# Stage2's edge loop with a lookahead of two groups instead of three, and six row buffers instead of eight

## The chip, the core and the metric

One Trainium2 chip, one of its cores. A core has TensorE (PE, matrix products into the accumulator memory PSUM), VectorE (DVE), ScalarE (ACT), GpSimd (POOL, which issues the gathers here) and SyncE (SP, which issues the other DMAs). They run beside each other and wait for each other by semaphores. The metric is the device time of one execution in microseconds (us).

## The reference

A graph network of two layers over 6250 nodes with 256 channels; 100,000 edges and a loop at each node. The part that the change touches is, of the second layer, the sums over edges of the graph attention (8 heads of 32 channels) and the products of keys and values of the linear attention (8 heads of 64):

```python
a_src = jnp.einsum('nhc,hc->nh', h, att_src)      # h = x @ W, per node and head
a_dst = jnp.einsum('nhc,hc->nh', h, att_dst)
e = a_src[src] + a_dst[dst]
e = jnp.where(e > 0, e, NEG_SLOPE * e)
m = jax.ops.segment_max(e, dst, num_segments=N)
ex = jnp.exp(e - m[dst])
denom = jax.ops.segment_sum(ex, dst, num_segments=N)
alpha = ex / (denom[dst] + 1e-16)
msg = h[src] * alpha[:, :, None]
out = jax.ops.segment_sum(msg, dst, num_segments=N)
...
k = _inst_norm(k)                                  # of x @ w_qkv, 8 heads
v = _inst_norm(v)
dots = jnp.einsum('bhnd,bhne->bhde', k, v)
```

## The kernel before

The program runs in stages: sorting of the edges by destination, Stage1 (first layer), the table of the second layer, Stage2, a finish, the router with Stage3. Only Stage2 is changed. Its work has two strands.

**Edges.** They are sorted into windows of 128 destination nodes and cut into 880 tiles of 128 edges; four tiles are a group q, so there are 220 groups. For a group:

- GpSimd (`pool`, L2134) issues four gathers from the table `tab1` in DRAM; each brings 128 rows of 264 numbers (features and source score) into the buffer `rows[q % ROWS]`. It waits (s_sum) until the group ROWS earlier has been summed.
- SyncE loads the destinations (`bc`), ScalarE turns them into a transposed one-hot matrix (`turned`: `far`, `hott`; L2212, L2216), and VectorE makes the plain one-hot (`one_hot`, `hotb`, L2282) that ScalarE widens to float32 (`whole_hot`, L2225).
- TensorE's `scores(q)` (L2152) are four small products that bring the destination score to each edge, into `pad`. There is one `pad`, and `scores` waits (s_zd) until VectorE has reduced the one before.
- VectorE's `exponents(q)` has three instructions: the reduction of `pad` into `zd` (L2293), `z` = zd + source score out of `rows` (L2297, it waits for the gathers), and `d` (L2303). ScalarE's `weight(q)` (L2234, L2235) takes the exponential into `wps`, of which there is one, and so waits for message(q-1).
- VectorE's `message(q)` (L2311) multiplies the rows by the weight, in place. `rows` lies in the store all_XT, so this instruction reads "all_XT<-all_XT,st_wps".
- TensorE's `sums(q, us)` (L2165) multiply rows by the one-hot, one product for each tile, into four banks `po`; they wait for message(q) and for a free bank. A float32 product is two matmul instructions. VectorE's `add` (L2320) adds each bank to `gat_sum`.

**Keys.** The 49 blocks of 128 nodes have one key block for four groups, n = q // 4, b = q % 4. TensorE's `keys` (L2175) multiplies features (`xtb`, loaded by SyncE in `features`) by 1024 columns of weights in two halves, each of two products, into the one bank `pkv`. ScalarE's `keys_taken` (L2244, L2245; b = 1 and 3) copies and squares each half. VectorE's `spread_of_keys` (L2324, b = 0), `variance` (L2329, L2330, b = 1) and `weigh_values` (L2334, L2339, b = 2) and ScalarE's `root` (L2249, b = 2) norm the block before, and `outer` (L2183, b = 3) adds its product to `pacc`.

The order on each engine is written out by hand; each engine works strictly by its own list, except for the waits. One pass over q is called an iteration here. In iteration q TensorE has sums(q) of tiles 0 and 1, scores(q+3), a piece of keys, sums(q) of tiles 2 and 3; VectorE has exponents(q+3), one_hot(q+5), add 0 and 1, message(q+2), add 2 and 3, key work. After q = 195 there are no keys, and after iteration 198 no key work on VectorE. At the start of its loop VectorE multiplies all of `gat_sum` in one instruction (L2372).

Stage3, the router's edge loop over 268 groups, is not changed. Its list on TensorE is sums(q), scores(q+2), and its VectorE list is exponents(q+2), ..., message(q+1); its reduction is L2892.

Of the kernel before, what the change touches and what calls it, by code (L numbers as in the profile page):

```python
# [15 lines left out]
P = 128  # L16
N = 6250
D = 256
C = D // P
W = -(-N // P)  # L20
NP = W * P
# [581 lines left out]
class Prelude:  # L603
# [6 lines left out]
    ROWS = 6  # L610
# [1400 lines left out]
class Stage2:  # L2011
# [3 lines left out]

    ROWS = 8
    HOTB = 4
    HOTT = 3  # L2020
    BCB = 6
    HOTF = 4
    XTB = 2
    BANKS = 4
    GROUPS = GSLOTS // GROUP
    KV = 2 * HEADS * HC1
# [14 lines left out]
    def __init__(self, f, nc, R):  # L2041
        self.nc, self.R = nc, R
        self.wkv = self.weights(R)
        at = C * self.KV
        self.rows = self.store(R, at, self.ROWS * GROUP * GROW).rearrange("p (b u d) -> p b u d", b=self.ROWS, u=GROUP)
        at += self.ROWS * GROUP * GROW
        self.kc = self.store(R, at, 2 * self.KV).rearrange("p (k n) -> p k n", k=2)
        at += 2 * self.KV
        assert at <= C * NP
        self.xtb = f.sb("xtb", [P, self.XTB, C, P])  # L2050
        self.sq = f.sb("sq", [P, self.KV])
        self.hotb = f.sb("hotb", [P, self.HOTB, P, GROUP], BF16)
        self.bc = f.sb("bc", [P, self.BCB, GROUP * P], BF16)
        self.pcol = f.sb("pcol", [P, 2])
        self.far = f.sb("far", [P, 2, GROUP * P], BF16)
        self.count = f.sb("count", [P, P, GROUP], BF16)
        self.hott = f.sb("hott", [P, self.HOTT, GROUP, P], BF16)
        self.hot = f.sb("hot", [P, self.HOTF, GROUP, P])
        self.adl = f.sb("adl", [P, W, PARTS, 2 * GH], BF16)
        self.zd = f.sb("zd", [P, GROUP, 2 * GH])  # L2060
        self.z = f.sb("z", [P, 2, GROUP, 2, GH])
        self.lm = f.sb("lm", [P, W, GH])
        self.d = f.sb("d", [P, 2, GROUP, GH])
        self.z0 = f.sb("z0", [P, W, GH])
        self.ssum = f.sb("ssum", [P, 2, HEADS])
        self.var = f.sb("var", [P, HEADS])
        self.std = f.sb("std", [P, HEADS])
        self.rs = f.sb("rs", [P, HEADS])
        self.po = f.ps("po", [P, self.BANKS, 512])
        self.pkv = f.ps("pkv", [P, 512])  # L2070
        self.pacc = f.ps("pacc", [P, 512])
        self.pad = f.ps("pad", [P, GROUP, PARTS, 2 * GH])
        self.wps = f.ps("wps", [P, GROUP, GH])
        self.zero = f.sb("zero", [P, 512], BF16)
        self.s_st, self.s_count, self.s_lm, self.s_d0, self.s_e0, self.s_a0, self.s_zero = (
            f.sem(n) for n in ("st", "count", "lm", "d0", "e0", "a0", "zero"))
        self.s_rows = [f.sem(f"rows{b}") for b in range(self.ROWS)]
        self.s_bc = [f.sem(f"bc{b}") for b in range(self.BCB)]
        self.s_hot, self.s_tt, self.s_hb, self.s_ad, self.s_z, self.s_d, self.s_ex, self.s_msg = (
            f.sem(n) for n in ("hot", "tt", "hb", "ad", "z", "d", "ex", "msg"))  # L2080
        self.s_zd, self.s_far, self.s_col = (f.sem(n) for n in ("zd", "far", "col"))
        self.s_sum, self.s_acc = f.sem("sum"), f.sem("acc")
        self.s_xt = [f.sem(f"xt{k}") for k in range(self.XTB)]
        self.s_kvp, self.s_kc, self.s_sq, self.s_red, self.s_var, self.s_std, self.s_rs, self.s_k1, self.s_kv = (
            f.sem(n) for n in ("kvp", "kc", "sq", "red", "var", "std", "rs", "k1", "kv"))
# [53 lines left out]
    def tensor(self, t):  # L2139
        R = self.R  # L2140

        def scores(q):
            if q >= self.GROUPS:
                return
            ws = self.windows(ENG.PE, q)
            t.wait_ge(self.s_tt, q + 1)
            if q == 0:
                t.wait_ge(self.s_lm, 1)
            else:
                t.wait_ge(self.s_zd, q)  # L2150
            for u in range(GROUP):
                mm = t.matmul(self.pad[:, u].rearrange("p k h -> p (k h)"), self.hott[:, q % self.HOTT, u],  # L2152
                              self.adl[:, bass.ds(ws[u], 1), :, :].rearrange("p a k h -> p (a k h)"),
                              start=(u == 0), stop=False, skip_group_check=True)
            mm.then_inc(self.s_ad, 1)
# [9 lines left out]
                t.matmul(self.po[:, m % self.BANKS, 0:GROW], self.hot[:, q % self.HOTF, u], self.rows[:, q % self.ROWS, u, :],  # L2165
                         start=True, stop=True).then_inc(self.s_sum, 1)

        def keys(n, b):
            half, c = divmod(b, C)
            if b == 0:  # L2170
                t.wait_ge(self.s_xt[n % self.XTB], 16 * (n // self.XTB + 1))
            if c == 0 and 2 * n + half:
                t.wait_ge(self.s_sq, 2 * n + half)
                t.wait_ge(self.s_kc, 2 * n + half)
            mm = t.matmul(self.pkv[:, :], self.xtb[:, n % self.XTB, c],  # L2175
                          self.wkv[:, c, half * 512:(half + 1) * 512], start=(c == 0), stop=(c == C - 1))
            if c == C - 1:
                mm.then_inc(self.s_kvp, 1)

        def outer(n):  # L2180
            t.wait_ge(self.s_k1, n + 1)
# [7 lines left out]
        t.matmul(self.pacc[:, :], self.zero[:, 0:P], self.zero[:, :], start=True, stop=False, skip_group_check=True)  # L2189
        scores(0)  # L2190
        scores(1)
        scores(2)
        for q in range(self.GROUPS):
            n, b = divmod(q, 4)
            sums(q, (0, 1))
            scores(q + 3)
            if n < W:
                keys(n, b)
            sums(q, (2, 3))
            if b == 3 and 1 <= n <= W:  # L2200
                outer(n - 1)
# [3 lines left out]
    def scalar(self, a):  # L2205
# [22 lines left out]
        def weight(q):  # L2228
            if q >= self.GROUPS:
                return  # L2230
            a.wait_ge(self.s_d, q + 1)
            if q:
                a.wait_ge(self.s_msg, q)
            a.activation(self.wps[:, :, :], self.d[:, q % 2], ACT.Exp).then_inc(self.s_ex, 1)  # L2234
            a.activation(self.rows[:, q % self.ROWS, :, self.FEAT:GROW], self.d[:, q % 2], ACT.Exp).then_inc(self.s_ex, 1)  # L2235
# [20 lines left out]
        a.activation(R.gat[:, :, self.FEAT:GROW], self.z0[:, :, :], ACT.Exp).then_inc(self.s_e0, 1)  # L2256
        weight(0)
        weight(1)
        turned(3)
        weight(2)  # L2260
        for q in range(self.GROUPS):
            n, b = divmod(q, 4)
            turned(q + 4)
            if b == 2 and 1 <= n <= W:
                root(n - 1)
            weight(q + 3)
            whole_hot(q + 3)
            if b in (1, 3) and n < W:
                keys_taken(n, b // 2)
# [3 lines left out]
    def vector(self, v):  # L2273
# [91 lines left out]
        exponents(0)  # L2365
        exponents(1)
        message(0)
        exponents(2)
        message(1)
        v.wait_ge(self.s_e0, 1)  # L2370
        a4 = R.gat[:, :, 0:self.FEAT].rearrange("p t (h c) -> p t h c", h=GH)
        st.then(v.tensor_tensor(a4, a4, R.gat[:, :, self.FEAT:GROW].unsqueeze(3).to_broadcast([P, W, GH, GC]), ALU.mult))  # L2372
# [1 line left out]
        for q in range(self.GROUPS):  # L2374
            n, b = divmod(q, 4)
            ws = self.windows(ENG.DVE, q)
            exponents(q + 3)
            one_hot(q + 5)
            add(q, ws, (0, 1))
            message(q + 2)  # L2380
            add(q, ws, (2, 3))
            if b == 0 and 1 <= n <= W:
                spread_of_keys(n - 1)
            if b == 1 and 1 <= n <= W:
                variance(n - 1)
            if b == 2 and 1 <= n <= W:
                weigh_values(n - 1)
# [838 lines left out]
```

## Time and profile before

| | us |
|---|---|
| runs, median (lowest to highest) | 4882.52 (4882.08 to 4886.01) |
| profiled execution, its own time | 4886.75 |
| profiled execution, span first to last instruction | 4885.0 |
| busy in the span: TensorE | 3889.8 |
| VectorE | 3247.1 |
| GpSimd | 2809.3 |
| ScalarE | 1995.4 |
| stretch before Stage2 | 0 to 2046 |
| Stage2 | 2046 to 3192 |
| finish, router and Stage3 | 3192 to 4885 |

The profile is of one execution. "Busy" is time in which an engine runs an instruction; shares of it are means over stages with different limits. A timeline row gives start, duration, engine, line, operation, output<-inputs and, in square brackets, how long the engine sat idle before it and what ended that. "issue" is idle time with no releaser that the profile shows. PEld is TensorE's weight load, beside its matmuls. The granted clock of TensorE is given as a share of 2.4 GHz.

### The profile page before, as it was taken

What the parts mean: (1) busy time and instruction counts of PE and PEld (TensorE: products, weight loads), DVE (VectorE), ACT (ScalarE), POOL (GpSimd) and SP (SyncE); (2) the same over time, 40 slices, a digit from 0 to 9 for tenths busy, and PEclk for the clock granted to TensorE, in tenths of its full rate; (3) what the DMA queues carried; (4) which work ended last, traced back from release to release, by engine and by line L of the source; (5) the groups of instructions that cost most, each with busy time, mean ns of one, the idle gap of its engine ahead of it and who ended that gap; (6) DMA issues with size and microseconds to landing.
All of it is one profiled execution on the core that took longest, in us unless ns stands there. A gap on an engine that the chain in (4) does not pass through costs nothing. (4 is left out here: it accounts for less than half of the span.)

```text
span 4885.0 us, 70134 instructions
## 1 busy us (share of the span) xinstructions
PE 3889.8 (80%) x18800; PEld 2541.1 (52%) x18802; DVE 3247.1 (66%) x10145; ACT 1995.4 (41%) x3703; POOL 2809.3 (58%) x2922
## 2 busy tenths in 40 slices
PE   7478789999999899577777777765278888888886
PEld 6344456666666566445555545435145555555544
DVE  7667275644645454688888888875566666666666
ACT  4122222232322323456666666502144444444443
POOL 0355476656655410277777777700777777777763
PEclk9999899999999999888888888885589989888888
DMA  1232321211111100445555555520211111111110
GB/s 59 54 88 61 101 46 34 43 38 32 42 29 38 26 11 0 148 130 140 139 140 140 140 140 144 130 64 10 43 9 18 14 13 13 13 13 13 13 13 15
DMA packets 237408, 287.86 MB, mean 59 GB/s; under 512 B 73047, under 2 KB 192245, under 8 KB 237037
## 3 DMA queue, kind: packets, MB, share of 16 engines
q0 software_dynamic: 105328, 175.77, 17.0%
q1 hardware_dynamic: 131708, 107.76, 7.3%
q8 instruction: 157, 2.57, 0.2%
q14 instruction: 215, 1.75, 0.1%
HBM read 253.72 MB, written 29.59 MB: 58 GB/s over the span
## 5 line engine op out<-in xcount | busy, mean ns | idle before, releaser
L2711 POOL DMA_INDIRECT st_rows<-tabr,router_rsrc x1072 | 1023.5, 955 | 392.4 <-issue 314.8
L1392 POOL DMA_INDIRECT st_rows<-tab,graph_gsrc x748 | 741.3, 991 | 500.1 <-PE st_pe L1415 299.2
L2134 POOL DMA_INDIRECT all_XT<-tab,graph_gsrc x880 | 858.6, 976 | 272.2 <-issue 246.1
L2165 PE MATMUL st_po<-all_XT,st_hot 128*128 128x264 f32 x1760 | 554.4, 453 | 100.1 <-DVE gat_sum L2320 98.8
L1645 ACT ACTIVATE st_h<-st_ph,st_shift,st_scale 128x448 f32<-128x448 f32 x448 | 324.0, 723 | 757.8 <-PE st_ph L1503 757.8
L2165 PEld LDWEIGHTS st_po<-all_XT,st_hot 128*128 128x128 f32 x1760 | 373.4, 223 | 329.7 <-issue 220.9
L2777 PE MATMUL st_py<-st_w,st_hid 128*128 128x256 f32 x1568 | 453.0, 440 | 0.5 <-ACT st_hid L2827 0.5
L2320 DVE TENSOR_TENSOR gat_sum<-gat_sum,st_po 128x264 f32 x880 | 375.4, 427 | 114.5 <-DVE gat_sum L2320 80.6
L1732 DVE TENSOR_TENSOR gcn_acc<-gcn_acc,st_pe 128x65 f32 x748 | 166.5, 223 | 381.5 <-PE st_pe L1415 290.3
L2765 PE MATMUL st_px<-all_XT,st_w 128*128 128x512 f32 (+1 forms) x832 | 410.2, 642 | 3.7 <-ACT st_hid L2827 3.7
L2175 PE MATMUL st_pkv<-all_XT,st_xtb 128*128 128x512 f32 x392 | 260.7, 752 | 173.3 <-ACT st_sq L2245 173.3
L1516 PE MATMUL st_po<-all_XT,st_h 128*128 128x256 f32 x1568 | 366.7, 385 | 13.5 <-DVE all_X L1822 10.0
L1503 PE MATMUL st_ph<-st_h,all_XT 128*128 128x448 f32 x896 | 363.3, 557 | 3.3 <-ACT st_h L1645 3.3
L1503 PE MATMUL st_ph<-st_xt,all_XT 128*128 128x448 f32 x896 | 361.8, 559 | 0.0
L2777 PEld LDWEIGHTS st_py<-st_w,st_hid 128*128 128x128 f32 x1568 | 321.5, 215 | 52.3 <-ACT st_hid L2827 0.6
L1516 PEld LDWEIGHTS st_po<-all_XT,st_h 128*128 128x128 f32 x1568 | 292.8, 192 | 67.2 <-issue 14.0
L2928 DVE TENSOR_TENSOR router_racc<-router_racc,st_po 128x60 f32 x1072 | 230.1, 215 | 120.1 <-DVE router_racc L2928 5.0
L2809 ACT ACTIVATE st_hott<-st_ptt 128x512 bf16<-128x512 bf16 x268 | 158.9, 593 | 305.1 <-PE st_ptt L2726 304.8
L2311 DVE TENSOR_TENSOR all_XT<-all_XT,st_wps 128x1024 f32<-128x1024 f32 x220 | 267.1, 1214 | 0.0
L2750 PE MATMUL st_po<-st_part,st_hotb 128*128 128x60 bf16 x1072 | 85.6, 204 | 226.4 <-DVE st_part L2919 225.5
L1822 DVE SCALAR_TENSOR_TENSOR all_X<-st_po,st_gate,all_X 128x256 f32 x392 | 168.4, 478 | 141.6 <-PE st_po L1516 127.8
L1503 PEld LDWEIGHTS st_ph<-st_xt,all_XT 128*128 128x128 f32 x896 | 172.1, 197 | 158.0 <-issue 136.4
(483 smaller groups left out, 6972.2 us busy)
## 6 DMA issues: line engine op xcount, KB each, us to landing
st_bc<-drow SPq DMA_DIRECT2D x220, 128.0 KB
st_rows<-tabr,router_rsrc POOLq DMA_INDIRECT x1072
all_XT<-tab,graph_gsrc POOLq DMA_INDIRECT x880
xtd<-tab_xt SPq DMA_DIRECT2D x98, 128.0 KB, 2.2
st_rows<-tab,graph_gsrc POOLq DMA_INDIRECT x748
tab<-gat_sum SPq DMA_DIRECT2D x7, 924.0 KB
all_XT<-xtd SPq DMA_DIRECT2D x49, 128.0 KB
st_xm<-xtd SPq DMA_DIRECT2D x49, 128.0 KB
```

The lines of the kernel that those rows point to most:

```text
L1392: g.indirect_dma_start(self.rows[:, b, u, :], None, self.R.tab0, bass.IndirectOffsetOnAxis(self.R.gsrc[:, t:t + 1], 0)).then_inc(self.s_ro ...
L1503: mm = t.matmul(self.ph[:, m % 3, 0:HALF], (self.w1, self.w2)[l][:, e, i, fb * P:(fb + 1) * P], src[:, i, h * HALF:(h + 1) * HALF], start= ...
L1516: mm = t.matmul(self.po[:, q % 2, j - 2 * k, :], self.h2[:, i, j * P:(j + 1) * P], self.wo[:, e, i, :], start=(i == 0), stop=(i == C - 1))
L1645: a.activation((self.h1, self.h2)[l][:, fb, h * HALF:(h + 1) * HALF], self.ph[:, m % 3, 0:HALF], ACT.Relu, bias=self.shift[:, l, i:i + 1], ...
L2134: g.indirect_dma_start(self.rows[:, b, u, :], None, self.R.tab1, bass.IndirectOffsetOnAxis(self.R.gsrc[:, t:t + 1], 0)).then_inc(self.s_ro ...
L2165: t.matmul(self.po[:, m % self.BANKS, 0:GROW], self.hot[:, q % self.HOTF, u], self.rows[:, q % self.ROWS, u, :], start=True, stop=True).th ...
L2175: mm = t.matmul(self.pkv[:, :], self.xtb[:, n % self.XTB, c], self.wkv[:, c, half * 512:(half + 1) * 512], start=(c == 0), stop=(c == C - 1))
L2311: v.tensor_tensor(m, m, self.wps[:, :, :].unsqueeze(3).to_broadcast([P, GROUP, GH, GC]), ALU.mult)\
L2320: v.tensor_tensor(aw, aw, self.po[:, (GROUP * q + u) % self.BANKS, 0:GROW], ALU.add).then_inc(self.s_acc, 1)
L2711: g.indirect_dma_start(self.rows[:, b, u, :], None, self.R.tabr, bass.IndirectOffsetOnAxis(self.R.rsrc[:, t:t + 1], 0)).then_inc(self.s_ro ...
L2765: mm = t.matmul(self.px[:, i, 0:n * P], self.w1[:, e, c, fb * P:(fb + 1) * P], R.XT[:, c, r * P:(r + n) * P], start=(c == 0), stop=(c == C ...
L2777: t.matmul(self.py[:, m % 2, 0:D], self.hid[:, (E1 * u + e) % 2, fb, j * P:(j + 1) * P], self.w2[:, e, fb, :], start=(fb == 0), stop=False)
```

## The change

The number of groups by which scores, exponents and message run ahead of sums goes from 3, 3, 2 to 2, 2, 1, and `turned` and `weight` likewise. `keys` does a whole half (two products) in b = 0 and b = 2, where it did one product in each group. ROWS falls from 8 to 6, XTB rises from 2 to 3, and `xtb` moves into the store.

```diff
--- before.py
+++ after.py
@@ -2015,12 +2015,12 @@
 
 
 
-    ROWS = 8
+    ROWS = 6
     HOTB = 4
     HOTT = 3
     BCB = 6
     HOTF = 4
-    XTB = 2
+    XTB = 3
     BANKS = 4
     GROUPS = GSLOTS // GROUP
     KV = 2 * HEADS * HC1
@@ -2046,8 +2046,8 @@
         at += self.ROWS * GROUP * GROW
         self.kc = self.store(R, at, 2 * self.KV).rearrange("p (k n) -> p k n", k=2)
         at += 2 * self.KV
-        assert at <= C * NP
-        self.xtb = f.sb("xtb", [P, self.XTB, C, P])
+        self.xtb = self.store(R, at, self.XTB * C * P).rearrange("p (k c t) -> p k c t", k=self.XTB, c=C)
+        assert at + self.XTB * C * P <= C * NP
         self.sq = f.sb("sq", [P, self.KV])
         self.hotb = f.sb("hotb", [P, self.HOTB, P, GROUP], BF16)
         self.bc = f.sb("bc", [P, self.BCB, GROUP * P], BF16)
@@ -2165,17 +2165,16 @@
                 t.matmul(self.po[:, m % self.BANKS, 0:GROW], self.hot[:, q % self.HOTF, u], self.rows[:, q % self.ROWS, u, :],
                          start=True, stop=True).then_inc(self.s_sum, 1)
 
-        def keys(n, b):
-            half, c = divmod(b, C)
-            if b == 0:
+        def keys(n, half):
+            if half == 0:
                 t.wait_ge(self.s_xt[n % self.XTB], 16 * (n // self.XTB + 1))
-            if c == 0 and 2 * n + half:
+            if 2 * n + half:
                 t.wait_ge(self.s_sq, 2 * n + half)
                 t.wait_ge(self.s_kc, 2 * n + half)
-            mm = t.matmul(self.pkv[:, :], self.xtb[:, n % self.XTB, c],
-                          self.wkv[:, c, half * 512:(half + 1) * 512], start=(c == 0), stop=(c == C - 1))
-            if c == C - 1:
-                mm.then_inc(self.s_kvp, 1)
+            for c in range(C):
+                mm = t.matmul(self.pkv[:, :], self.xtb[:, n % self.XTB, c],
+                              self.wkv[:, c, half * 512:(half + 1) * 512], start=(c == 0), stop=(c == C - 1))
+            mm.then_inc(self.s_kvp, 1)
 
         def outer(n):
             t.wait_ge(self.s_k1, n + 1)
@@ -2189,13 +2188,12 @@
         t.matmul(self.pacc[:, :], self.zero[:, 0:P], self.zero[:, :], start=True, stop=False, skip_group_check=True)
         scores(0)
         scores(1)
-        scores(2)
         for q in range(self.GROUPS):
             n, b = divmod(q, 4)
             sums(q, (0, 1))
-            scores(q + 3)
-            if n < W:
-                keys(n, b)
+            scores(q + 2)
+            if b in (0, 2) and n < W:
+                keys(n, b // 2)
             sums(q, (2, 3))
             if b == 3 and 1 <= n <= W:
                 outer(n - 1)
@@ -2256,14 +2254,12 @@
         a.activation(R.gat[:, :, self.FEAT:GROW], self.z0[:, :, :], ACT.Exp).then_inc(self.s_e0, 1)
         weight(0)
         weight(1)
-        turned(3)
-        weight(2)
         for q in range(self.GROUPS):
             n, b = divmod(q, 4)
-            turned(q + 4)
+            turned(q + 3)
             if b == 2 and 1 <= n <= W:
                 root(n - 1)
-            weight(q + 3)
+            weight(q + 2)
             whole_hot(q + 3)
             if b in (1, 3) and n < W:
                 keys_taken(n, b // 2)
@@ -2365,8 +2361,6 @@
         exponents(0)
         exponents(1)
         message(0)
-        exponents(2)
-        message(1)
         v.wait_ge(self.s_e0, 1)
         a4 = R.gat[:, :, 0:self.FEAT].rearrange("p t (h c) -> p t h c", h=GH)
         st.then(v.tensor_tensor(a4, a4, R.gat[:, :, self.FEAT:GROW].unsqueeze(3).to_broadcast([P, W, GH, GC]), ALU.mult))
@@ -2374,10 +2368,10 @@
         for q in range(self.GROUPS):
             n, b = divmod(q, 4)
             ws = self.windows(ENG.DVE, q)
-            exponents(q + 3)
+            exponents(q + 2)
             one_hot(q + 5)
             add(q, ws, (0, 1))
-            message(q + 2)
+            message(q + 1)
             add(q, ws, (2, 3))
             if b == 0 and 1 <= n <= W:
                 spread_of_keys(n - 1)
```

TensorE, from the first group of Stage2 on; its four score products with the waits of the first (st_zd before, under the name st1_nd), sums with the wait for message and hot in the first of each group. Before:

```order
L2165 MATMUL st_po<-all_XT,st_hot 128x264 [waits tab0_xd4,st1_hf]
L2165 MATMUL st_po<-all_XT,st_hot 128x264
L2089 TENSOR_LOAD graph_gwin
L2152 ISA [waits st1_nd,tab0_xd3]
L2152 MATMUL st_pad<-st_adl,st_hott 128x48
...
L2175 MATMUL st_pkv<-all_XT,st_xtb 128x512 [waits st1_var]
L2165 MATMUL st_po<-all_XT,st_hot 128x264 x2
L2165 MATMUL st_po<-all_XT,st_hot 128x264 [waits st1_mv,tab0_xd4,st1_hf]
L2165 MATMUL st_po<-all_XT,st_hot 128x264 [waits st1_mv]
L2089 TENSOR_LOAD graph_gwin
```

After the change:

```order
L2165 MATMUL st_po<-all_XT,st_hot 128x264 [waits tab0_xd2,st1_sa]
L2165 MATMUL st_po<-all_XT,st_hot 128x264
L2089 TENSOR_LOAD graph_gwin
L2152 ISA [waits st1_x,tab0_xd1]
L2152 MATMUL st_pad<-st_adl,st_hott 128x48
...
L2175 MATMUL st_pkv<-all_XT 128x512 [waits st1_bs]
L2175 MATMUL st_pkv<-all_XT 128x512
L2165 MATMUL st_po<-all_XT,st_hot 128x264 x2
L2165 MATMUL st_po<-all_XT,st_hot 128x264 [waits st1_hr,tab0_xd2,st1_sa]
L2165 MATMUL st_po<-all_XT,st_hot 128x264 [waits st1_hr]
L2089 TENSOR_LOAD graph_gwin
```

What moved: the two key products stand together, and scores follow the same two sums as before, but they are those of q+2 and not q+3; the sums ahead of them wait for a message that is one iteration nearer.

VectorE, from the stage's first exponents to iteration 0. Before:

```order
L2311 TENSOR_TENSOR all_XT<-all_XT,st_wps 128x4x256 [waits st1_x]
L2293 TENSOR_REDUCE st_zd<-st_pad 128x64 [waits tab0_xd6,tab0_xd5]
L2297 TENSOR_TENSOR st_z<-st_zd,all_XT 128x64 [waits deg_counted,st1_nd]
L2303 SCALAR_TENSOR_TENSOR st_d<-st_z 128x32 [waits st1_x,tab0_xd6]
L2311 TENSOR_TENSOR all_XT<-all_XT,st_wps 128x4x256 [waits st1_x]
L2372 TENSOR_TENSOR gat_sum<-gat_sum 128x49x256 [waits deg_loaded]
L2282 TENSOR_TENSOR st_hotb<-st_count,graph_gdst 128x512 [waits tab0_xd4,cst_made]
L2089 TENSOR_LOAD graph_gwin
L2293 TENSOR_REDUCE st_zd<-st_pad 128x64 [waits tab0_xd6,tab0_xd5]
L2297 TENSOR_TENSOR st_z<-st_zd,all_XT 128x64 [waits deg_summed,st1_nd]
```

After the change:

```order
L2307 TENSOR_TENSOR all_XT<-all_XT,st_wps 128x4x256 [waits tab0_xd6]
L2366 TENSOR_TENSOR gat_sum<-gat_sum 128x49x256 [waits deg_loaded]
L2278 TENSOR_TENSOR st_hotb<-st_count,graph_gdst 128x512 [waits tab0_xd2,cst_made]
L2089 TENSOR_LOAD graph_gwin
L2289 TENSOR_REDUCE st_zd<-st_pad 128x64 [waits tab0_xd4,tab0_xd3]
L2293 TENSOR_TENSOR st_z<-st_zd,all_XT 128x64 [waits deg_counted,st1_x]
```

What moved: the third exponents and the second message (L2311, now L2307) no longer stand ahead of the multiplication of gat_sum (L2372, now L2366); the exponents inside the loop are of group 2 in iteration 0, no longer of group 3.

## Rows read from the trace of the kernel before

**Rows 1.** Busy us of each engine, instructions, clock, DMA share, GB/s; Stage2.
```profile
2046.00:3192.00 1146.00, 854.73 (x3424) 551.01 (x3425) 965.64 (x2246) 726.45 (x1445) 858.62 (x880) 0.84 0.49 136
```

**Rows 2.** GpSimd's gathers, L2134: ns min/median/max; who waited: us, times.
```profile
L2134 POOL DMA_INDIRECT all_XT<-tab,graph_gsrc x880: 942/946/13395, 2047.3 to 3172.8; - x176
...
  DVE st_z L2297: 9.2, 6
```

**Rows 3.** Waits in Stage2, 2046 to 3192 us: total us, times, longest.
```profile
PE st_pkv L2175 <- ACT st_sq L2245: 173.3, 97, 2.0
...
DVE st_zd L2293 <- PE st_pad L2152: 14.9, 41, 0.6
```

**Rows 4.** Timeline: start us, us, instruction, idle before; one key block, VectorE, then TensorE.
```profile
2601.60 0.35 DVE L2293 TENSOR_REDUCE st_zd<-st_pad 128x64 f32<-128x192 f32 x1
...
2603.77 1.21 DVE L2311 TENSOR_TENSOR all_XT<-all_XT,st_wps 128x1024 f32<-128x1024 f32 x1
...
2606.56 0.36 DVE L2293 TENSOR_REDUCE st_zd<-st_pad 128x64 f32<-128x192 f32 x1 [0.31 <-issue]
...
2608.63 1.21 DVE L2311 TENSOR_TENSOR all_XT<-all_XT,st_wps 128x1024 f32<-128x1024 f32 x1
2610.10 0.43 DVE L2320 TENSOR_TENSOR gat_sum<-gat_sum,st_po 128x264 f32 x1 [0.25 <-PE st_po L2165]
2610.98 0.43 DVE L2320 TENSOR_TENSOR gat_sum<-gat_sum,st_po 128x264 f32 x1 [0.45 <-PE st_po L2165]
...
2612.64 0.36 DVE L2293 TENSOR_REDUCE st_zd<-st_pad 128x64 f32<-128x192 f32 x1 [0.39 <-PE st_pad L2152]
...
2614.72 1.21 DVE L2311 TENSOR_TENSOR all_XT<-all_XT,st_wps 128x1024 f32<-128x1024 f32 x1
...
2616.98 0.36 DVE L2293 TENSOR_REDUCE st_zd<-st_pad 128x64 f32<-128x192 f32 x1
...
2622.29 0.35 DVE L2293 TENSOR_REDUCE st_zd<-st_pad 128x64 f32<-128x192 f32 x1
...
2607.00 2.08 PE L2175 MATMUL st_pkv<-all_XT,st_xtb 128*128 128x512 f32 x2 [1.76 <-ACT st_sq L2245]
2608.86 3.64 PE L2165 MATMUL st_po<-all_XT,st_hot 128*128 128x264 f32 x8
2612.34 0.26 PE L2152 MATMUL st_pad<-st_adl,st_hott 128*128 x4
2612.45 1.10 PE L2175 MATMUL st_pkv<-all_XT,st_xtb 128*128 128x512 f32 x2
```

**Rows 5.** Timeline of the part without key work; VectorE, TensorE.
```profile
3104.40 0.23 DVE L2297 TENSOR_TENSOR st_z<-st_zd,all_XT 128x64 f32<-128x64 f32 x1
...
3136.40 0.43 DVE L2320 TENSOR_TENSOR gat_sum<-gat_sum,st_po 128x264 f32 x1 [0.21 <-DVE gat_sum L2320]
...
3136.88 0.30 PEld L2165 LDWEIGHTS st_po<-all_XT,st_hot 128*128 128x128 f32 x2 [0.28 <-DVE gat_sum L2320]
...
3137.47 0.60 PE L2152 MATMUL st_pad<-st_adl,st_hott 128*128 x4
...
3178.44 0.23 DVE L2297 TENSOR_TENSOR st_z<-st_zd,all_XT 128x64 f32<-128x64 f32 x1
```

**Rows 6.** Timeline of the stage's start, and its last gather; VectorE, GpSimd.
```profile
2067.23 13.22 DVE L2372 TENSOR_TENSOR gat_sum<-gat_sum 128x12544 f32<-128x12544 f32 x1
...
2083.20 0.23 DVE L2297 TENSOR_TENSOR st_z<-st_zd,all_XT 128x64 f32<-128x64 f32 x1 [1.89 <-DMA all_XT<-tab,graph_gsrc]
...
2088.20 0.23 DVE L2297 TENSOR_TENSOR st_z<-st_zd,all_XT 128x64 f32<-128x64 f32 x1 [0.70 <-DMA all_XT<-tab,graph_gsrc]
...
2067.87 13.39 POOL L2134 DMA_INDIRECT all_XT<-tab,graph_gsrc  x1 [0.30 <-issue]
...
3172.78 0.95 POOL L2134 DMA_INDIRECT all_XT<-tab,graph_gsrc  x1 [0.30 <-issue]
```

**Rows 7.** Waits of VectorE after 3300 us, Stage3: total us, times, longest.
```profile
DVE st_zd L2892 <- PE st_pad L2739: 204.5, 194, 3.5
```

## The prediction

> **What bounds the kernel now.** The change touches one stage, the graph-attention loop (Stage2). I read four views in this order. First the busy time by stage [rows 1]: the stage runs from 2046 to 3192 us, VectorE is busy for 965.64 of its 1146 us, GpSimd 858.62, TensorE 854.73 at a mean clock of 0.84. No engine is full, so the answer lies in waits. Second, GpSimd's gathers [rows 2]: 880 of them, median 946 ns, and VectorE's z waited for landed rows only 9.2 us in all. From the end of the 13.39 us gather (the sixteenth) to the last one at 3172.78 there are 863 steps in 1091.2 us [rows 6], 1.264 us each, 5.06 us a group: the gather queue never pauses, and is a floor of 20.23 us for four groups. Third, the waits [rows 3]: VectorE's reduction of the scores (zd) waited for TensorE 14.9 us in all, 41 times of 220, and TensorE's key product waited 173.3 us for ScalarE's square. Fourth, VectorE's timeline: from z of iteration 0 at 2083.20 to z of iteration 199 at 3104.40 [rows 5, 6] it takes 1021.2 us, 5.13 us an iteration, 20.53 us for four (one key block). This is longer than the floor, and z is not waiting for rows: in the key part the loop of VectorE, TensorE and ScalarE is the bound. Behind it, without key work, 17 iterations take 74.04 us (z at 3104.40 and 3178.44) [rows 5], 4.355 each, faster than the gathers, and VectorE catches up.
>
> **The loop in single steps** [rows 4]. Iterations b = 0 to 3 of a key block differ by their key work on VectorE. Starts of zd: 2601.60 (b=1), 2606.56 (b=2), 2612.64 (b=3), 2616.98 (b=0), 2622.29. In b=2 three waits for TensorE stand: the third add begins 2610.10 where message start + 1.13 gives 2609.76 (0.34), the fourth 0.24 later than the usual 0.64 spacing, zd 0.39. Without them b=2 is 5.11 us, and the four are 4.96 + 5.11 + 4.34 + 5.31 = 19.72 us. From the end of message to the next zd VectorE has this much of its own work: b=3 1.05 us (2614.72 + 1.21 to 2616.98), b=1 1.58 (2603.77 + 1.21 to 2606.56), b=2 1.83, b=0 over 2 us, an iteration without key work 1.05.
>
> **Part 1: lookahead 3 to 2.** Before, the order is: sums of q, then scores of q+3, and message(q) was two VectorE iterations back, so sums(q) need only a free bank. Now message(q) is the one of the iteration just ending, and scores(q+2) stand behind sums(q) on TensorE. So VectorE's next zd waits for a chain that begins at message's end: semaphore, two sums, four score matmuls. Its price c at full clock [rows 5]: an add ends at 3136.83 and the weight load it released starts at 3136.88 (0.05); that sum and the register work take until the scores at 3137.47 (0.59), which last 0.60; the other sum is about 0.54; zd starts 0.04 after the scores. c = 0.05 + 0.54 + 0.59 + 0.60 + 0.04 = 1.82 us. If the scores ran as in a backlog, 0.26 us (the row at 2612.34) [rows 4], c would be 1.48. I take 1.82, since TensorE comes out of a wait here, as in the row it is from. New stall: b=3 0.77, b=1 0.24, b=2 and b=0 none (their reductions and products on VectorE cover it). Cycle at full clock: 19.72 + 1.01 = 20.73, against 20.53 now: +0.2 us.
>
> Stage 3 has this very order (sums(q), scores(q+2), message(q+1) in the iteration before), and there zd waits for scores 194 times in 268 groups, 204.5 us, 1.05 us each [rows 7], where Stage2 has 41 in 220, 14.9 us. That is why I trust the chain.
>
> **Part 2: keys in halves.** Four matmul instructions now stand together, after the scores of b=0 and b=2, instead of two in every group; work is the same. In b=1 and b=3 nothing changes but that TensorE is free. At full clock the four take 2.2 us (2 × 1.10) and the first sum behind them 0.54 + about 0.2: 2.94 us after zd starts, and VectorE's third add comes 3.20 us after (2606.56 to 2609.76). It is covered, by 0.26 us. The 173.3 us that TensorE waits for ScalarE's square will largely go, as TensorE reaches keys later; it was worth only the b=2 waits already taken out above (0.97).
>
> **Part 3: the clock.** In every key block now the clock is halved about once: the keys at 2607.00 last 2.08 us and those at 2612.45 1.10; the eight sum instructions between them last 3.64, 1.82 for two sums [rows 4]. Ahead of them TensorE had waited 1.76 us for the square. It costs little now, since scores are a group ahead. After the change the same slow stretch is on the chain: two sums take 1.82 instead of 1.18 (+0.64), the keys 2 × 1.86 = 3.72, the first sum result 1.24 after them (2608.86 to 2610.10): 4.96 against 3.20, a stall of 1.76. Together 2.4 us for each block in which it falls there. TensorE will be idle in b=1 in one piece of some 2.4 us (message ends 2.04 + 3.28 us after the one before, of which the chain and two more sums fill 1.82 + 1.1), so I don't expect the slow stretch to vanish. Ends: in no block (20.73 us) or in every one (23.1 us). I take one block in four, because the idle time is no more than now and work stands denser in b=0 and b=2: 20.73 + 0.6 = 21.33. Over 199 / 4 = 49.75 blocks: 0.80 × 49.75 = +40 us.
>
> **Part 4: the rest.** Tail without keys: zd of iterations 199 to 217, 19 of them, each + 0.77 and a quarter of 0.64: 0.93 × 19 = +18. The loop is then 5.2 us, just over the gathers' 5.06. Start: z of group 4 is bound by gathers at 2088.20 both ways; it stood in iteration 1 and now stands in iteration 2, so the loop is one iteration (5.0 us) further: -5. The ring of 8 row buffers becomes 6: a gather round is released by sums(q) some 3.9 us after zd of iteration q, takes 5.06 and lands 1.9 us later (last of group 3 ends 2081.26, z 2083.20), and is wanted four iterations (20 us) on: 9 us to spare, nothing. The third xtb buffer loads features earlier, nothing waited for them: nothing. One scores, exponents and turned less ahead of the loop is in the start term.
>
> Sum: 40 + 18 - 5 = +53 us on the profiled execution's 4886.75 us gives 4939.8; the median of the timed runs is 4882.52, so 4935.
>
> One step leans on a rule. The 13.22 us multiplication of the sums (L2372) and a gather of 13.39 us run side by side [rows 6]. The Trainium skill, "SBUF — State Buffer", section "SBUF: two separate sides", says that a VectorE operation with two SBUF inputs and a GpSimd operation that reads SBUF exclude each other for the whole instruction. The trace agrees as far as 13.22 beside 13.39 can. The change starts this multiplication earlier, ahead of the exponents of group 2 and message(1). By the rule it then holds up a gather of group 2 instead, the rest queue behind as now, and the start term is 5.0; if that gather had been slow by itself, group 3 would have landed by the multiplication's end, and the term would be 5.0 + 1.89 = 6.9.
>
> **Rivals.** (A) Slow clock in every block: 49.75 × 2.6 + 19 × 1.41 - 5 = +151, 5033 us. For it: it does fall in every block now. Against: with another block length it need not fall at the same place.
> (B) The chain is covered (scores 0.26 us, clock full): blocks 19.72 + 0.43 = 20.15, under the gathers' 20.23, so they are the bound, and the end hangs on the last landing, 3172.78 + 0.95 + 1.94 = 3175.7. Now z of the last group starts at 3178.44, 2.8 us later, and one round of four adds (0.64 each, 2.6) fewer stands behind it after the change: about -5 us, 4878 us. Against it stands stage 3.
> (C) Faster: as B, and gathers speed up too. The mean gather is 976 ns, the median 946; over 880 that is 26 us, of which 12.4 are the one blocked gather. -5 - 14 = -19, 4864 us; it decides only if the loop falls under 20.0 us, that is if c is under about 1.3 us. VectorE's operations are the same in number, so I see no reason for shorter gathers.
> (D) Ring of six too short: it bites only if landing takes over 11 us where 1.9 is seen; each us beyond that is 1/6 us a group, 37 us in all: 4972 us.
>
> **Chances.** Forecast (4900 with no slow block, to 4990 with over half of them) 0.61; A and all beyond 4990 0.14; B 0.15; C 0.05; D 0.05. A difference under 0.2% (9.8 us) can't be told from none. Faster 0.05 (C), same 0.15 (B), slower 0.80. Range for eight in ten: 4886 to 5005; the forecast's own is 4900 to 4990.
>
> **What would show it.** Right: VectorE zd waiting for TensorE st_pad well over a hundred times in the stage, 0.7 us or more in iterations b=0 and in the tail, 5.1 to 5.3 us an iteration there; TensorE's sums waiting for the message product; its wait for the square mostly gone; gathers with gaps at the starts of groups. The time between gathers' first and last start some 50 us longer. Wrong: zd waits as rare as now (B), or z waiting for gathers (D). The clock in the stage under 0.75 would be A.

## The result: slower by 2.8%, and the profile after

The changed kernel takes 5021.92 us (median of 8 runs, 5015.46 to 5031.68), the kernel before 4885.12 in the same session (8 runs): ratio 1.0283, interval 1.0271 to 1.0294, 137 us. The forecast was 4935 with a range of 4886 to 5005. The sign was right, the size was not, and the time is over the upper end of the range, in the region of rival A.

By stage, 128 us of it lie in Stage2. Stretch, busy us of TensorE, its weight loads, VectorE, ScalarE, GpSimd, then granted clock, DMA share, GB/s:

```profile
2046.00:3320.00 1274.00, 912.70 (x3409) 577.25 (x3409) 964.97 (x2233) 726.43 (x1443) 850.52 (x880) 0.80 0.47 122
```

VectorE's work is what it was in [rows 1] (964.97 against 965.64 us), the clock went from 0.84 to 0.80, and the stage is 128 us longer. The last 4 us lie behind the stage. Three rows of VectorE's timeline (start, duration, instruction) serve as milestones of the loop: z in iterations 1, 199 and 216.

```profile
2082.47 0.23 DVE L2293 TENSOR_TENSOR st_z<-st_zd,all_XT 128x64 f32<-128x64 f32 x1
...
3225.32 0.23 DVE L2293 TENSOR_TENSOR st_z<-st_zd,all_XT 128x64 f32<-128x64 f32 x1
...
3312.54 0.23 DVE L2293 TENSOR_TENSOR st_z<-st_zd,all_XT 128x64 f32<-128x64 f32 x1
```

Iteration 1 begins at 2082.47 where it began at 2088.20 [rows 6]: -5.7. Iterations 1 to 199 take 1142.85 us, 5.772 each, against (3104.40 - 2088.20) / 198 = 5.132 before [rows 5, 6]: +126.7. The 17 iterations of the tail from there to z of iteration 216 take 87.22 us, 5.131 each, against 74.04, 4.355 each: +13.2. From that z to the end of the span it is 1704.5 us against 1706.6: -2.1. Together that is the 132 us between the spans (4885.0 and 5017.0). So the key part has nearly all of it, 2.56 us for each block of four iterations.

Waits of the stage (total us, times, longest), TensorE, then VectorE, then GpSimd; the last row is VectorE's in the kernel before:

```profile
PE st_po L2165 <- DVE all_XT L2307: 294.5, 127, 12.9
PE st_pkv L2175 <- ACT st_sq L2243: 54.8, 79, 0.8
...
DVE gat_sum L2316 <- PE st_po L2165: 134.0, 112, 2.2
...
DVE st_zd L2289 <- PE st_pad L2152: 59.0, 93, 1.4
...
POOL all_XT L2134 <- PE st_po L2165: 165.3, 90, 2.9
...
DVE gat_sum L2320 <- PE st_po L2165: 32.7, 100, 0.8
```

TensorE now waits for the message (L2307) 294.5 us. Its wait for the square fell from 173.3 to 54.8. VectorE's zd waits 59.0 us where it waited 14.9 [rows 3]. But the largest new wait on VectorE is another one: its adds wait 134.0 us for the sums, up to 2.2 at a time, where they waited 32.7 and at most 0.8. One steady key block, VectorE:

```profile
2700.84 1.21 DVE L2307 TENSOR_TENSOR all_XT<-all_XT,st_wps 128x1024 f32<-128x1024 f32 x1
...
2703.41 0.36 DVE L2289 TENSOR_REDUCE st_zd<-st_pad 128x64 f32<-128x192 f32 x1 [0.38 <-PE st_pad L2152]
...
2705.49 1.22 DVE L2307 TENSOR_TENSOR all_XT<-all_XT,st_wps 128x1024 f32<-128x1024 f32 x1
2708.90 0.43 DVE L2316 TENSOR_TENSOR gat_sum<-gat_sum,st_po 128x264 f32 x1 [2.20 <-PE st_po L2165]
2709.78 0.43 DVE L2316 TENSOR_TENSOR gat_sum<-gat_sum,st_po 128x264 f32 x1 [0.45 <-PE st_po L2165]
...
2718.42 1.21 DVE L2307 TENSOR_TENSOR all_XT<-all_XT,st_wps 128x1024 f32<-128x1024 f32 x1
2720.83 0.43 DVE L2316 TENSOR_TENSOR gat_sum<-gat_sum,st_po 128x264 f32 x1 [1.20 <-PE st_po L2165]
...
2727.30 0.36 DVE L2289 TENSOR_REDUCE st_zd<-st_pad 128x64 f32<-128x192 f32 x1 [0.38 <-PE st_pad L2152]
```

and TensorE in the same stretch:

```profile
2702.10 1.16 PE L2165 MATMUL st_po<-all_XT,st_hot 128*128 128x264 f32 x4 [2.12 <-DVE all_XT L2307]
...
2704.12 3.75 PE L2175 MATMUL st_pkv<-all_XT 128*128 128x512 f32 x4 [0.75 <-ACT st_sq L2243]
...
2716.56 3.53 PE L2175 MATMUL st_pkv<-all_XT 128*128 128x512 f32 x4 [0.71 <-ACT st_sq L2243]
```

The block is 2727.30 - 2703.41 = 23.89 us long. In b=0 the four key instructions start at 2704.12 and last 3.75 us. The third add should start 1.13 us after the message does, at 2706.62, and starts at 2708.90: 2.28 late; the fourth loses 0.24 more. In b=2 the keys last 3.53 and the third add comes at 2720.83 in place of 2719.55: 1.28. zd waits 0.38 once (2703.41, 2727.30). That is 4.18 us on top of the 19.72 of VectorE's own steps, and makes the 23.9. Nine tenths of it hang on the keys, one tenth on the chain from the message that the prediction was built on.

Another block of the same trace ran its keys of b=0 at full clock. Here are VectorE's zd of b=0, the third add behind it, zd of b=2 and zd of the next b=0, and then TensorE's keys:

```profile
2213.47 0.36 DVE L2289 TENSOR_REDUCE st_zd<-st_pad 128x64 f32<-128x192 f32 x1 [0.36 <-PE st_pad L2152]
...
2216.74 0.43 DVE L2316 TENSOR_TENSOR gat_sum<-gat_sum,st_po 128x264 f32 x1
...
2224.52 0.36 DVE L2289 TENSOR_REDUCE st_zd<-st_pad 128x64 f32<-128x192 f32 x1 [1.11 <-PE st_pad L2152]
...
2234.18 0.36 DVE L2289 TENSOR_REDUCE st_zd<-st_pad 128x64 f32<-128x192 f32 x1 [0.36 <-PE st_pad L2152]
...
2214.20 1.96 PE L2175 MATMUL st_pkv<-all_XT 128*128 128x512 f32 x4 [0.76 <-ACT st_sq L2243]
```

The instructions and their order are the same, but the keys last 1.96 us, the third add shows no wait, and the block takes 2234.18 - 2213.47 = 20.71 us instead of 23.89. Counted over the timeline, 70 of the 97 groups of four key instructions behind the first group last 3.4 us or more, and the third add behind each comes 0.9 to 2.3 us late. The 22 that last at most 2.6 us delay it by 0.07 at most. Of the 48 key blocks behind the first, 32 take 23.8 us or more and 16 take 20.6 to 22.2.

### The profile page after: what moved, and what is told of

Its sections match the earlier page's. It is cut to its first block and busy times, and to the rows that moved or that the text cites. A ratio compares the mean times of both kernels' runs of the same rounds, so it can differ in the third digit from the quotient of the medians.

```text
span 5017.0 us, 70134 instructions
## 1 busy us (share of the span) xinstructions
PE 3946.2 (79%) x18800; PEld 2567.0 (51%) x18802; DVE 3255.1 (65%) x10145; ACT 1996.4 (40%) x3703; POOL 2800.0 (56%) x2922
## 5 line engine op out<-in xcount | busy, mean ns | idle before, releaser
L2134 POOL DMA_INDIRECT all_XT<-tab,graph_gsrc x880 | 850.5, 966 | 411.3 <-issue 241.5
L2165 PE MATMUL st_po<-all_XT,st_hot 128*128 128x264 f32 x1760 | 557.4, 458 | 295.4 <-DVE all_XT L2307 294.5
L2175 PE MATMUL st_pkv<-all_XT 128*128 128x512 f32 x392 | 324.2, 975 | 54.8 <-ACT st_sq L2243 54.8
L2307 DVE TENSOR_TENSOR all_XT<-all_XT,st_wps 128x1024 f32<-128x1024 f32 x220 | 266.9, 1213 | 0.0
```

The lines of the kernel that those rows point to most:

```text
L2134: g.indirect_dma_start(self.rows[:, b, u, :], None, self.R.tab1, bass.IndirectOffsetOnAxis(self.R.gsrc[:, t:t + 1], 0)).then_inc(self.s_ro ...
```

## The experiments

Two theories were set against each other first. Theory K says that the clock makes the loss: TensorE waits for the message, then runs keys at half clock. Theory P says that the place makes it: four key instructions in a row stand between the scores and sums 2, 3. All are compared with the kernel before, run on the same chip.

### One part at a time

Keys in halves alone, all else as before (`keys` itself is that of the change):

```diff
-            if n < W:
-                keys(n, b)
+            if b in (0, 2) and n < W:
+                keys(n, b // 2)
```

> The kernel before with the keys in halves alone (two products in b=0 and b=2), lookahead 3, 8 row buffers. Theory K (clock): the loss comes from TensorE waiting for the message ahead of the keys, after which keys and sums run at half clock; with lookahead 3 that wait isn't there, so the key block stays near 20.5 us and the time within 15 us of before. Theory P (place): four key instructions between the scores and sums 2, 3 hold those sums up by themselves; then most of the loss is here, 60 us or more over before.

Measured: 5045.91, ratio 1.0329 (1.0311 to 1.0346), +160 us, more than the whole change. TensorE and VectorE of that kernel in one block:

```profile
2701.64 3.64 PE L2175 MATMUL st_pkv<-all_XT,st_xtb 128*128 128x512 f32 x4 [1.97 <-ACT st_sq L2244]
...
2713.29 3.78 PE L2175 MATMUL st_pkv<-all_XT,st_xtb 128*128 128x512 f32 x4 [1.90 <-ACT st_sq L2244]
...
2705.88 0.43 DVE L2319 TENSOR_TENSOR gat_sum<-gat_sum,st_po 128x264 f32 x1 [1.97 <-PE st_po L2165]
...
2718.09 0.43 DVE L2319 TENSOR_TENSOR gat_sum<-gat_sum,st_po 128x264 f32 x1 [1.81 <-PE st_po L2165]
```

The keys last 3.64 and 3.78 us here too, and the third adds wait 1.97 and 1.81. The wait ahead of the keys is not the one for the message but 1.97 and 1.90 for ScalarE's square. So the first half of theory K, that lookahead 2 brings the slow clock, is refuted. No block escapes here: 96 of the 97 groups last 3.4 us or more, where it was 70 of 97 in the changed kernel, which is why the loss is larger.

Lookahead 2 alone (`turned` and `weight` likewise), with keys(n, b) in each group, 8 row buffers and two xtb buffers:

```diff
-            scores(q + 3)
+            scores(q + 2)
...
-            exponents(q + 3)
+            exponents(q + 2)
...
-            message(q + 2)
+            message(q + 1)
```

> Lookahead 2 alone: keys stay one product in each group, 8 row buffers. Theory K: TensorE now waits for the message in every iteration and the clock falls, but a single product at half clock (1.86) + first sum 1.24 still fits in the 3.20 us to the third add; what is left is the stall at zd, 0.36 at full and 1.40 at half clock, in b=3 and b=1: 15 to 70 us over before. Theory P: only the zd stall at full clock, 0.36 us in b=3 and the tail: 20 us over before. If the two parts only work together, e1 and e2 will add up to much less than the 137 us of the whole change.

Measured: 4893.26, ratio 1.0016 (1.0007 to 1.0026), +7 us, under both expectations. Its stage still has slow stretches:

```profile
2702.90 1.90 PE L2175 MATMUL st_pkv<-all_XT,st_xtb 128*128 128x512 f32 x2 [0.72 <-ACT st_sq L2244]
...
DVE st_zd L2290 <- PE st_pad L2152: 37.7, 94, 1.1
DVE gat_sum L2317 <- PE st_po L2165: 25.7, 78, 0.6
...
2200.00:3000.00 800.00, 591.07 (x2506) 385.00 (x2506) 674.86 (x1606) 536.90 (x1059) 606.53 (x636) 0.91 0.51 141
```

One key product takes 1.90 us at half clock, and VectorE's adds wait 25.7 us from 2100 to 3100 us, hardly other than before (29.6). The chain from the message costs 37.7 us of zd waits in these 1000 us, 23.8 more than before. Most of that is given back by zd's idle time that the profile calls issue, 0.9 us after 15.6. Why that fell was not tried.

The ring alone, six row buffers and three xtb buffers in the store:

```diff
-    ROWS = 8
+    ROWS = 6
...
-    XTB = 2
+    XTB = 3
```

> Row buffers 6 instead of 8 and three xtb buffers in the store, alone; lookahead 3 and keys as before. Both theories: nothing, within 10 us of before. The gathers may now pause for sums, since group q+6 is freed only by sums(q), while VectorE's exponents are at q+3: if a gather round (5.06 us plus 1.9 landing) comes late, up to 40 us slower, and z would wait for DMA.

Measured: 4889.57, ratio 1.0006 (0.9996 to 1.0016): no difference clear of noise, though z waited 16.2 us for gathers in that trace and 9.2 before. And the changed kernel with the ring put back:

> The changed kernel with 8 row buffers and two xtb buffers again (lookahead 2, keys in halves). If the ring takes no part: 5022, within 12 us of the changed kernel, and z waits for gathers as rarely. If the 165 us that GpSimd waits for sums in the changed kernel are a cause and not a result: 30 us or more faster than it.

Measured: 5025.22, ratio 1.0276 (1.0259 to 1.0292), the changed kernel's time. GpSimd waits 163.7 us for sums there as well (165.3 in the changed kernel): the gathers' pauses are a result of the slow loop. The ring takes no part that the times show, in either setting.

### The clock, with the order left as it is

The changed kernel with work for TensorE where it waits; L2202 of that kernel is the added line:

```diff
+            if (b in (1, 3) or n >= W) and q + 1 < self.GROUPS:
+                for _ in range(6):
+                    t.matmul(self.pacc[:, :], self.zero[:, 0:P], self.zero[:, :], start=False, stop=False,
+                             skip_group_check=True)
```

> The changed kernel with six more matmuls of zeros (bf16, 512 columns, added to pacc, which stays what it is) at the end of iterations b=1 and b=3 and of each iteration without keys: they run where TensorE waits for the message. Theory K: the clock stays at full, the keys take 2.0 us in place of 3.5 to 3.75, the stalls at the third add (2.20 and 1.20 us) go, a key block is near 20.3 us, and the time falls by 110 us or more against the change, to 4880 to 4910. Theory P: the clock rises too but the third add still waits over 1 us twice in a block, and at least 70 us of the loss stay.

Measured: 4887.5, ratio 1.0006 (0.9996 to 1.0015). Of the 137 us 134 are back, though TensorE has more to do. TensorE, VectorE's waits, and the window from 2200 to 3000 us:

```profile
2701.55 1.98 PE L2175 MATMUL st_pkv<-all_XT 128*128 128x512 f32 x4 [0.72 <-ACT st_sq L2247]
...
2716.27 1.46 PE L2202 MATMUL st_pacc<-st_zero 128*128 128x512 bf16 x6
...
DVE st_zd L2293 <- PE st_pad L2152: 36.6, 91, 1.1
DVE gat_sum L2320 <- PE st_po L2165: 15.1, 17, 2.0
...
2200.00:3000.00 800.00, 647.75 (x2930) 403.14 (x2967) 673.81 (x1601) 535.33 (x1057) 603.83 (x632) 0.96 0.53 140
```

The keys take 1.98 us in this block, the clock is 0.96, and adds wait 15.1 us for sums; 6 of the 97 key groups still last 3.4 us or more. At full clock the grouped keys fit into VectorE's 3.2 us, here as in the fast blocks of the changed kernel.

The same fill at the end of b=1 only:

```diff
+            if b == 1 and n < W and q + 1 < self.GROUPS:
```

> The changed kernel with the six zero matmuls only at the end of b=1, ahead of b=2's sums and keys. If each slow stretch comes from the wait ahead of it, the keys of b=2 run at full clock (1.9 us; its third add no longer waits 1.20) and those of b=0 stay slow (3.75, the wait of 2.20 us stays): about half of the loss goes, 4950 to 4985. If the clock follows the activity of the whole block, both pieces recover or neither does: under 4900 or over 5010.

Measured: 4911.57 (four runs, 4902.64 to 4940.09), ratio 1.0075 (1.0048 to 1.0101), between what the two ideas expected and nearer to the second. TensorE: the sums that had waited for the message in b=0, the keys of b=0, the keys of b=2, and those of the next b=0:

```profile
2700.22 1.16 PE L2165 MATMUL st_po<-all_XT,st_hot 128*128 128x264 f32 x4 [2.04 <-DVE all_XT L2311]
...
2702.24 1.96 PE L2175 MATMUL st_pkv<-all_XT 128*128 128x512 f32 x4 [0.77 <-ACT st_sq L2247]
...
2712.21 1.98 PE L2175 MATMUL st_pkv<-all_XT 128*128 128x512 f32 x4 [0.71 <-ACT st_sq L2247]
...
2722.13 2.72 PE L2175 MATMUL st_pkv<-all_XT 128*128 128x512 f32 x4
...
2200.00:3000.00 800.00, 603.14 (x2693) 384.75 (x2731) 673.63 (x1601) 534.16 (x1054) 596.77 (x625) 0.95 0.53 138
```

The fill stands only ahead of b=2, yet the keys of the first b=0 take 1.96 us too, behind an unfilled wait of 2.04 us for the message; those of the next b=0 are partly slow, 2.72. Behind the first block, 41 of 48 groups in b=2 last at most 2.6 us and 25 of 48 in b=0, where in the changed kernel it was 10 and 11. So a slow stretch is not simply the answer to the one wait ahead of it, and the fill helps the half that it stands in front of more. A slow stretch makes the block longer, and so leaves TensorE idle for more of it. That this is how the slow loop keeps itself up is an argument and was not tried by itself.

### The place, with the clock left free

The changed kernel, keys behind sums 2 and 3:

```diff
+            sums(q, (2, 3))
             if b in (0, 2) and n < W:
                 keys(n, b // 2)
-            sums(q, (2, 3))
```

> The changed kernel with the keys moved behind sums 2 and 3 in the same iteration: nothing of VectorE's next adds stands behind them. Theory of place and clock together (four key instructions at half clock last 3.6 us, more than the 3.2 us that VectorE gives, and at full clock 2.0): the clock may still fall, but no add waits over 0.5 us and the time is 4880 to 4892, the gather queue being the bound (20.2 us a block). Theory of the clock alone (slow matmuls cost wherever they stand): the keys then fill the wait for the message, the clock may rise or not, and if its granted mean stays near 0.80 the time stays over 4950.

Measured: 4893.82, ratio 1.0016 (1.0007 to 1.0025): 128 of the 137 us are back by moving two lines, 2 us more than the upper end I gave. TensorE's longest waits did not shrink, but nobody on VectorE waits for what follows them:

```profile
2604.25 1.16 PE L2165 MATMUL st_po<-all_XT,st_hot 128*128 128x264 f32 x4 [3.07 <-DVE all_XT L2307]
...
2616.20 1.88 PE L2175 MATMUL st_pkv<-all_XT 128*128 128x512 f32 x4
2618.77 1.16 PE L2165 MATMUL st_po<-all_XT,st_hot 128*128 128x264 f32 x4 [0.68 <-DVE all_XT L2307]
...
DVE st_zd L2289 <- PE st_pad L2152: 54.9, 106, 1.4
...
DVE gat_sum L2316 <- PE st_po L2165: 1.3, 3, 0.6
...
2200.00:3000.00 800.00, 563.49 (x2507) 365.05 (x2507) 673.84 (x1604) 535.66 (x1057) 606.15 (x633) 0.93 0.54 140
```

TensorE waits 3.07 us for the message at 2604.25, and the adds wait 1.3 us in all. The clock rose as well (0.93), and no key group lasted over 3.1 us, so this run doesn't part place from clock. TensorE has 0.68 us to spare behind the keys at 2616.20, less than the 1.87 that half clock would add (3.75 against 1.88), so that slow keys in this place would cost nothing is not shown. What is shown: with the keys ahead of sums 2 and 3 a full clock is enough (the fill, and the fast blocks of the changed kernel), and there it is the slow groups that cost.

The same move in the kernel before:

> The kernel before (lookahead 3, one key product in each group, 8 rows) with keys behind sums 2 and 3. The three TensorE waits in b=2 (0.97 us a block) should go and the loop drop from 20.5 to the gathers' 20.2 us a block; since the last gather ends only some 5 us ahead of what a gather-bound end would need, the time gains 2 to 6 us: 4879 to 4884. If instead the key's wait for ScalarE's square now delays sums of the next group, 5 to 20 us slower.

Measured: 4886.71, ratio 0.9999 (0.9990 to 1.0008): no gain, where 2 to 6 us were expected, though its mean clock rose. The same window of both traces, this kernel ahead of the one before, and then who waited for gathers in this one:

```profile
2200.00:3000.00 800.00, 671.18 (x2523) 350.52 (x2521) 676.91 (x1612) 539.32 (x1064) 607.96 (x631) 0.98 0.51 140
...
2200.00:3000.00 800.00, 614.34 (x2497) 403.28 (x2496) 677.53 (x1601) 534.49 (x1056) 607.30 (x633) 0.85 0.50 140
...
  DVE st_z L2297: 54.2, 51
```

z now waits 54.2 us for gathers, 51 times, after 9.2 and 6 times [rows 2]: the gather queue is the bound there, the floor of the prediction. What the run adds is that the mean clock, 0.98 against 0.85, is worth nothing where that queue is the bound.

### The gather that is held up

With keys last, and a second copy of the exponentials in PSUM for the multiplication of gat_sum (TensorE's first keys wait until it has been read; the semaphores are left out below):

```diff
+        a.activation(self.pkv[:, 0:W * GH].rearrange("p (t h) -> p t h", h=GH), self.z0[:, :, :], ACT.Exp)\
...
-        st.then(v.tensor_tensor(a4, a4, R.gat[:, :, self.FEAT:GROW].unsqueeze(3).to_broadcast([P, W, GH, GC]), ALU.mult))
+        e0 = self.pkv[:, 0:W * GH].rearrange("p (t h) -> p t h", h=GH)
+        st.then(v.tensor_tensor(a4, a4, e0.unsqueeze(3).to_broadcast([P, W, GH, GC]), ALU.mult))
```

> As the kernel with keys last, and ScalarE writes the exponentials that the large multiplication of gat_sum (13.22 us) reads also into the PSUM bank pkv, from which VectorE takes them, so that this instruction has one input in SBUF and not two. If two SBUF inputs are what holds a gather up for 13.39 us, that gather takes about 1 us, the last gather ends 12 us earlier, and the time is 6 to 13 us under the kernel with keys last. If the hold comes from the length of the instruction or its in-place write, the gather stays at 13.4 us and nothing changes.

Measured: 4892.19, ratio 1.0011 (1.0002 to 1.0020). That is the time of keys last, within the noise. Gathers (ns min/median/max, first and last start) and the multiplication:

```profile
L2134 POOL DMA_INDIRECT all_XT<-tab,graph_gsrc x880: 940/946/1712, 2045.1 to 3172.1; - x176
...
2059.96 13.21 DVE L2371 TENSOR_TENSOR gat_sum<-gat_sum,st_pkv 128x12544 f32<-128x12544 f32 x1
```

The multiplication is as long as ever (13.21 us), but no gather takes over 1.712 us, where the longest took 13.39 [rows 2, 6]. So neither its length nor its writing in place is what holds the gather up. The mechanism was right and the gain absent: z waits for no gather in this trace, while zd waits 55.5 us for scores from 2100 to 3100 us. With lookahead 2 that chain holds the loop.

Both edits on the kernel before, so with lookahead 3:

> The kernel before (lookahead 3, one key product in each group, 8 rows) with keys behind sums 2 and 3 and with the exponentials of the large multiplication read from PSUM. The gather queue is free of the 13.39 us hold, and lookahead 3 keeps the zd wait away, so neither the gathers (20.2 us a block from an earlier start) nor the loop (19.7 us of VectorE work a block) should hold: if the gathers bind, 8 to 12 us faster than before, 4873 to 4877. If the loop needs more than 20.2 us a block even so, it will be 0 to 5 us faster, and z will never wait for a gather.

Measured: 4872.36, ratio 0.9976 (0.9967 to 0.9985), 11 us under the kernel before and 0.6 us under the 4873 to 4877 that I expected for a bound by gathers. It is the fastest of all. The copy in PSUM without keys last was not run, so how much each edit gives here is open.

```profile
L2134 POOL DMA_INDIRECT all_XT<-tab,graph_gsrc x880: 942/946/1708, 2045.4 to 3159.8; - x176
...
  DVE st_z L2301: 39.2, 39
```

The last gather starts at 3159.8, 13 us ahead of before, and z waits for gathers 39.2 us in 39 places: the gather queue is the bound.

## Why the prediction was wrong, step by step

**What bounds the kernel**: right in the main. The stage, the loop of 5.13 us against the gathers' 5.06, and gathers as the floor all hold. But a quicker loop in the key part was worth nothing by itself: keys last gained nothing until the floor was lowered.

**Part 1, lookahead**: the chain is there (TensorE waits for the message, zd for the scores), but c was too large. With the message as releaser, zd starts 1.36 us after its end (2700.84 + 1.21 to 2703.41), not 1.82: the scores took 0.28, as in a backlog, and the stall is 0.38 and not 0.77. Alone this part costs 7 us. Its terms at full clock, with those of the start and the tail, had been 0.2 × 49.75 = 10 and 0.77 × 19 = 15, less 5 for the start: 20.

**Part 2, keys in halves**: "it is covered, by 0.26 us" holds at full clock only, and barely. The sum let the keys start with zd, but in b=0 TensorE first waits for ScalarE's square, and they start 0.73 us later (2213.47 to 2214.20). The third add then comes 3.27 us after zd where it could come 3.21 after: the cover is used up. I made the sum at full clock first and treated the clock as a surcharge with a small weight. The half-clock price was 1.76 us for the third add in the prediction and 1.28 and 2.28 in the trace; of the 2.28, 0.71 are this late start (2703.41 to 2704.12).

**Part 3, the clock**: here the prediction failed. "One block in four", and one slow stretch in it, was chosen because idle time seemed no larger than now. In the trace 32 of 48 blocks are slow throughout, and such a block has two slow stretches, one in each half of the keys. They cost 2.52 and 1.28 us, with the chain's 0.38 it is 4.18, and the old block's waits, 20.53 - 19.72 = 0.81, go away: 3.4 us in a block with both. The mean over the stage is 2.56 us a block, 127 us in all, since the other 16 blocks take 20.6 to 22.2 us. Both ends of the prediction were near, 20.73 us with no slow stretch (20.71 in the block shown, though with a zd wait of 1.11 in it that was not foreseen) and 23.1 with one (23.9 with two); it was the share of slow blocks that was far off. I had also laid the slow clock at the door of the wait for the message. Keys in halves with lookahead 3 does the same or worse (+160 us) and lookahead 2 alone costs 7, so the grouping of the keys is the cause: it leaves b=1 and b=3 without key work and puts all of it where sums 2 and 3 wait behind it, and there the slow clock costs.

**Part 4**: start -5.0 predicted, -5.7 seen; tail +18 predicted, +13.2 seen. Two errors met in the tail: a zd wait at full clock is 0.36 us there and not 0.77, but seven of the 19 are 1.40. Ring and xtb nothing, as said.

**Rivals**: A (5033) came nearest, with every block slow where two thirds are, one slow stretch priced where there are two, and a chain that was too dear, so its nearness is partly luck. It had got 0.14. B's covered chain was half true. C's shorter gathers and D's short ring did not show. The rule on two SBUF inputs held: in the changed kernel the multiplication and the gather beside it stand so (VectorE, then GpSimd):

```profile
2060.90 13.22 DVE L2366 TENSOR_TENSOR gat_sum<-gat_sum 128x12544 f32<-128x12544 f32 x1
...
2061.55 13.39 POOL L2134 DMA_INDIRECT all_XT<-tab,graph_gsrc  x1 [0.30 <-issue]
```

It moved, the gather was held up for 13.39 us in the new place, the twelfth gather (group 2) in place of the sixteenth, and reading one input from PSUM freed it. The Trainium skill, "SBUF — State Buffer", section "SBUF: two separate sides", says that a VectorE operation with two SBUF inputs and a GpSimd operation that reads SBUF exclude each other for the whole instruction. The trace agrees: 13.39 us with two inputs in SBUF and at most 1.71 with one.

## What to carry to other kernels

Work that only has to be done some time should stand on an engine's list behind the instruction that another engine waits for, and in small pieces: here two lines moved are worth 128 us, though the clock rose with them. When a block fits by a margin of tenths at full clock, make the sum at half clock as well, and take that as the forecast wherever the trace of before already shows slow stretches. Ask what the bound is before buying a better clock: 0.85 to 0.98 brought nothing while the gather queue was the bound.

## What the runs showed of the hardware

- The clock of TensorE depended on how the same work was spread: 0.84 over the stage with one key product a group ahead of sums, 0.80 with two every second group and lookahead 2 (0.79 with lookahead 3, 2200 to 3000 us); between 2200 and 3000 us 0.98 with one behind sums. More work (zeros) raised the changed kernel's to 0.96 and made it 134 us faster.
- Six products of zeros in one of four iterations, ahead of one key piece, raised the mean clock to 0.95 (0.81 without): 41 of 48 of these pieces then lasted at most 2.6 us, and 25 of 48 of the other.
- A gather issued beside a float32 multiplication of 13.2 us on VectorE took 13.39 us when both of its inputs lay in SBUF; with one in PSUM those beside it took 0.95.
- What stays open: which property of the spread makes the clock fall. The runs show that with the keys grouped ahead of sums 2 and 3 it falls at either lookahead, not how the chip decides.
